# Scaled values of a head formed in halves, and one by one in the very last head, in the product-key layer of a two-layer graph network

## What was changed

After every fourth down product of a head VectorE forms four scaled values, in place of eight after the eighth. In the last head of the last tile it forms each one by itself. ScalarE waits for the group that its next diagonal needs. Every group costs VectorE one wait for its own last down product and one instruction. Down products, diagonals, up products and gathers stay what they were, in the same order.

```diff
--- before.py
+++ after.py
@@ -55,6 +55,7 @@
 TK = 8
 GPT = PH * TK
 AHEAD = 2
+HALF = TK // 2
 SLOTS = 23
 EPS = 1e-5
 CONSTANTS = 18
@@ -816,8 +817,10 @@
                         head_queries(t + 2, 0)
                     if more and h == 7:
                         score_exponentials(t + 1, 1 - k)
-                    act.wait_ge(s_vals, t * PH + (h + 1))
+                    part = 1 if t == T - 1 and h == PH - 1 else HALF
                     for g in range(TK * h, TK * h + TK):
+                        if g % part == 0:
+                            act.wait_ge(s_vals, (t * GPT + TK * h) // HALF + (g - TK * h) // part + 1)
                         act.wait_ge(s_slot, t * GPT + (g + 1 + SLOTS - 4))
                         act.activation(diag[g % 4], ident[:, :], ACT.Copy, scale=vals[:, g:g + 1]).then_inc(s_dg, 1)
                 if norm:
@@ -1326,9 +1330,11 @@
                         last = v.tensor_tensor_reduce(out=down, in0=xcur[k], in1=down, scale=1.0,
                                                       scalar=0.0, op0=ALU.mult, op1=ALU.add,
                                                       accum_out=inner[:, g:g + 1])
-                    link(last)
-                    v.scalar_tensor_tensor(vals[:, TK * h:TK * h + TK], inner[:, TK * h:TK * h + TK], 0.0,
-                                           soft[k][:, TK * h:TK * h + TK], ALU.max, ALU.mult).then_inc(s_vals, 1)
+                        if (g + 1) % part == 0:
+                            lo, hi = g + 1 - part, g + 1
+                            link(last)
+                            v.scalar_tensor_tensor(vals[:, lo:hi], inner[:, lo:hi], 0.0, soft[k][:, lo:hi],
+                                                   ALU.max, ALU.mult).then_inc(s_vals, 1)
                     if norm and h == 2:
                         mixer_variance(t + 2)
                     if norm and h == 3:
```

## What the kernel has to compute

```python
def _L1_ffn_ref(...):          # on layernorm(x), 1250 rows
    q = (x @ Wq + bq).reshape(-1, 8, 128)
    s1 = einsum('bhc,hnc->bhn', q[..., :64], keys[:, 0]); s2 = ...   # the other half, keys[:, 1]
    s1t, i1 = top_k(s1, 8); s2t, i2 = top_k(s2, 8)
    ...
    scores, best = lax.top_k(all_scores, 8)
    indices = take_along_axis(all_idx, best, axis=-1)     # row numbers
    w_d = w_down[indices]
    w_u = w_up[indices]
    inner = jnp.einsum('bd,bhkd->bhk', x, w_d)
    vals = jax.nn.relu(inner) * jax.nn.softmax(scores, axis=-1)
    out = jnp.einsum('bhk,bhkd->bd', vals, w_u)
```

## Baseline

| | |
|---|---|
| median of 3 runs | 1947.24 us (1945.03 to 1951.11) |
| the profiled execution's own time | 1946.17 us |
| its span in the profile | 1944.5 us |
| PE busy | 1707.4 us, 88% |
| DVE busy | 1268.7 us, 65% |
| ACT busy | 412.6 us, 21% |
| POOL busy | 931.8 us, 48% |
| gathers' queue (q0) | 348.17 MB, 47.0% of 16 engines' span |

### Its profile

One profiled execution on the slowest core, in us unless ns is written; L12 is line 12 of the kernel. 1 busy time (PEld: TensorE's weight loads), 2 busy tenths in 40 slices (PEclk: granted clock), 3 DMA queues, 4 the chain that ended last, 5 costly groups with the idle time before them and its releaser, 6 DMA issues.

```text
span 1944.5 us, 28428 instructions
## 1 busy us (share of the span) xinstructions
PE 1707.4 (88%) x8675; PEld 934.6 (48%) x8675; DVE 1268.7 (65%) x3337; ACT 412.6 (21%) x992; POOL 931.8 (48%) x1130
## 2 busy tenths in 40 slices
PE   5979999999789997999998689889898898989777
PEld 3328777877343443444445435434353443434332
DVE  4439888887465212820242897888878788897754
ACT  2100000000210120200122234333333333333222
POOL 1007666655301252000000577777777777777773
PEclk9979999999786798999999799999999999999999
DMA  4000000000402485200001699999999999999995
GB/s 154 0 0 2 2 2 2 2 2 2 141 1 76 105 195 101 87 0 0 0 0 66 253 393 408 409 409 409 409 409 408 408 394 409 401 396 410 402 410 229
DMA packets 118863, 384.42 MB, mean 198 GB/s; under 512 B 14189, under 2 KB 19693, under 8 KB 118747
## 3 DMA queue, kind: packets, MB, share of 16 engines
q0 software_dynamic: 97536, 348.17, 47.0%
q1 hardware_dynamic: 21210, 34.70, 5.1%
HBM read 368.73 MB, written 14.09 MB: 197 GB/s over the span
## 4 chain that ended last, share of the span: by engine, by line
PE 56%; DVE 13%; DMA 12%; issue 5%; POOL 4%; ACT 2%; DVEq 0%; POOLq 0%; SPq 0%; ACTq 0%
PE PS L1503 12%; PE PS L1794 11%; DMA ARENA<-in_L_ffn_w_dram,WREG 8%; PE PS L1489 5%; PE PS L1672 5%; DVE ARENA L1326 4%; PE PS L1586 3%; POOL ARENA L674 2%; PE PS L1608 2%; PE PS L1619 2%; PE PS L1553 2%; PE PS L1709 2%; PE PS L1660 2%; PE PS L1694 2%; PE PS L1682 2%
## 5 line engine op out<-in xcount | busy, mean ns | idle before, releaser
L674 POOL DMA_INDIRECT ARENA<-in_L_ffn_w_dram,WREG x416 | 410.1, 986 | 430.0 <-DVE WREG L1301 291.4
L1794 PE MATMUL PS<-ARENA 128*128 128x512 f32 x832 | 390.2, 619 | 80.2 <-ACT ARENA L822 80.2
L822 ACT ACTIVATE ARENA<-ident,WREG 128x128 f32<-128x128 f32 x640 | 231.4, 396 | 527.1 <-DVE WREG L1330 332.5
L596 POOL TENSOR_TENSOR XNT<-WREG,wparts 128x128 bf16 x400 | 217.1, 566 | 251.1 <-issue 141.5
L1794 PEld LDWEIGHTS PS<-ARENA 128*128 128x128 f32 x832 | 160.4, 197 | 286.8 <-issue 167.9
L1503 PEld LDWEIGHTS PS<-XNT,WREG 128*128 128x128 bf16 x2800 | 163.7, 98 | 36.1 <-issue 32.8
L1007 DVE TENSOR_SCALAR WREG<-iota,edgef,windows 128x1280 bf16<-128x1280 int16 x280 | 168.1, 655 | 16.4 <-PE PS L1503 16.1
L1503 PE MATMUL PS<-XNT,WREG 128*128 128x128 bf16 x2800 | 173.7, 219 | 0.0
L1326 DVE CUSTOM_DVE_ANT_0 ARENA<-wparts,ARENA 128x512 f32<-128x512 f32 x208 | 136.6, 690 | 45.7 <-DMA ARENA<-in_L_ffn_w_dram,WREG 45.3
L1326 DVE CUSTOM_DVE_ANT_0 ARENA<-edgef,ARENA 128x512 f32<-128x512 f32 x208 | 135.4, 690 | 35.3 <-DMA ARENA<-in_L_ffn_w_dram,WREG 35.1
L1794 PE MATMUL PS<-XNT,ARENA 128*128 128x512 f32 x224 | 109.4, 625 | 23.3 <-ACT ARENA L822 23.3
(11 more groups left out here) (354 smaller groups left out, 2319.5 us busy)
## 6 DMA issues: line engine op xcount, KB each, us to landing
ARENA<-in_L_ffn_w_dram,WREG POOLq DMA_INDIRECT x416, 11.6
ARENA<-in_L_ffn_W_dram SPq DMA_DIRECT2D x12, 512.0 KB, 5.0
WREG<-in_L_mix_w_qkv_T_dram SPq DMA_DIRECT2D x1, 3072.0 KB, 10.2
X<-in_x_dram SPq DMA_DIRECT2D x1, 2560.0 KB, 11.0
norm_rows<-XN SPq DMA_DIRECT2D x10, 256.0 KB, 3.2
stream_rows<-X SPq DMA_DIRECT2D x10, 256.0 KB, 2.1
X<-stream_rows SPq DMA_DIRECT2D x10, 256.0 KB, 4.5
out_dram<-X SPq DMA_DIRECT2D x9, 256.0 KB
```

The source lines that it names most:

```text
L596: return pool.tensor_tensor(ohd[o].rearrange("p (q c) -> p q c", q=4), eq32[:, ds(b * WIN, WIN)].unsqueeze(1).to_broadcast([P, 4, WIN]), w ...
L674: pool.indirect_dma_start(slot[n % SLOTS], None, d["L1_ffn_w"], bass.IndirectOffsetOnAxis(ap=rowid[k][:, g:g + 1], axis=0)).then_inc(s_gat ...
L822: act.activation(diag[g % 4], ident[:, :], ACT.Copy, scale=vals[:, g:g + 1]).then_inc(s_dg, 1)
L1794: last = mm(bank(6 + k), diag[g % 4], slot[(t * GPT + g) % SLOTS][:, D:2 * D], start=g == 0, stop=g == GPT - 1)
```

## Expected

The prediction took the gathers (DMA at 409 GB/s) to set the pace where the change acts. From 1947.2 us it took 7 for the tail and 3 for the start, giving 1937 us, range 1931 to 1942.5.

## Timing with the edit

Run time went down by 0.50%.

| | before | after |
|---|---|---|
| median | 1945.78 us (17 runs, with the three told ahead) | 1935.60 us (17 runs, 1932.53 to 1942.96) |
| ratio | | 0.9950, 95% interval 0.9938 to 0.9961 |
| the profiled execution's own time | 1946.17 us | 1932.53 us |
| span | 1944.5 us | 1930.8 us |
| DVE busy | 1268.7 us | 1281.8 us |

The change takes about 10 us off, 0.5% (0.39 to 0.62%). The forecast was 1937 us. The profiled execution after is its fastest run, so its 13.7 us overstate the gain: its first gather starts 4.0 us earlier (1074.02 against 1078.03 us), which lies ahead of the changed code.

What follows compares the result with a forecast made beforehand.

Steps and rivals of the forecast that it cites:

- Gathers set the pace in mid-stage: Last stage, steady stretch: gathers bound it, DMA share 1.03 at 409 GB/s, an estimated 1.28 us per gather.
- The tail, 7 us: End of kernel: seven of eight up products run between landings, about one follows the last diagonal; 7 to 8 us off.
- The start, 2 to 4 us, counted as 3: Stage start: GpSimd's two waits for slots, 7.06 and 2.42 us, shrink by 2 to 4 us together, kept to the end.
- the fifth product free the first slots: Stage start: fifth product frees the first slot group; with halves GpSimd's first wait ends about 1.7 us sooner.
- the second wait shrinks as well: Stage start: GpSimd's second wait for slots, 2.42 us, also gets shorter; both waits together 2 to 4 us.
- The added scalings cost nothing: VectorE: one more scaling per head, seven in the very last, 0.18 us each, fit its idle time; no cost.
- The low clock as the way to lose: Last two heads: low-clocked TensorE queues up, tail gains nothing, VectorE work delays gathers 2 to 5 us: 1951 us; slower 0.04.

## Afterwards

### Why the prediction was right, and which of its steps missed

**Main cause.** The change saves about 10 us, and most of them lie behind the last gather (7.7 of the 9.7 us that the two traces show from the first gather to the end). From the start of the last down product to the end the kernel took 13.7 us before and 6.0 after. Before, the last head's eight scaled values came after its eighth down product, so all eight up products followed (8.85 us); after, one followed (1.14 us). Changing just the last two heads (halves, then one by one), and leaving the other 78 as they were, gave 5.95 us and took 4.7 us off the time (2.9 to 6.4). The smaller part lies ahead: with halves in all heads but those two, the way from the first gather to the last down product took 851.3 us, against 854.4 and 854.6 in the two kernels with eight together up to there, and 852.8 in the kernel before. By the time of whole runs that part is 1.6 us, from a loss of 0.4 to a gain of 3.3, so it is not shown to be more than nothing; the traces put it at 1.5 us with that kernel and at 2.0 us with the whole change. The forecast of 7 and 3 us off came out as 7.7 and 2.0 us in the traces; that the sum fits so well is in part luck, as the two errors cancel.

**Gathers set the pace in mid-stage: right.** From the first gather to the last down product it took 851 to 855 us with eight together or in halves. The gain comes where gathers are not running at full rate.

**The tail, 7 us: right in size (7.7), incomplete in its condition.** The prediction counted only the products of the last head. With the last head one by one and all others eight together the tail was 8.8 us, not 6.0, and the kernel gained 0.18% only (0.08 to 0.29). There TensorE ran 16 products back to back, 14.02 us, from the scaled values of the head before. A product takes 0.88 us and a slot lands every 1.25 us, so each landing leaves TensorE 0.37 us to catch up, and the 7 us of eight products released at once can't be worked off within the last eight landings. Halves in that head as well, with the 78 before it untouched, brought the tail to 5.95 us. Halves and single values are thus one mechanism at the end, not two that add up: halves everywhere, with none one by one, left four products and 8.5 us. The prediction counted halves for the start of the stage only; that the change has them in the head before the last too, and so has the tail that was forecast, was luck.

**The start, 2 to 4 us, counted as 3: right in sign, two of its steps wrong, its size open.** The prediction had the fifth product free the first slots, and made 1.7 us of it. It is the first product that does: 23 slots less 20 gathers leave three free, GpSimd waits for four, and in both traces its gather starts 2.88 us after the first product. So the first wait fell by what the values came sooner, 2.5 us (7.06 to 4.59), and not by 1.7. The other step that failed is "the second wait shrinks as well". It was 2.42 us before and 3.27 after, and between 3.2 and 3.4 us in every kernel that starts with halves; but two kernels that start with eight together, in the code of before, had 3.47 and 3.48. Only the kernel with every value by itself had a shorter one than 2.42 us (1.11). It ends when TensorE has done head 0's products, the scores (1.13 us) and a later tile's mixer output (3.70 us), in this order and without a gap, and then head 1's first product; values that come sooner do not move that order. TensorE began it 2.6 us sooner, counted from the first gather (26.55 against 29.18 us), but its first eight products took 9.68 us against 8.59. The granted clock differed there:

```profile
1107.20:1110.00 2.80, 2.79 (x4) 1.24 (x5) 2.51 (x11) 1.23 (x4) 0.00 (x0) 0.50 0.12 47
1110.00:1115.80 5.80, 5.80 (x16) 2.41 (x14) 5.33 (x18) 1.61 (x5) 4.49 (x5) 0.99 0.66 200
```

```profile
1100.50:1104.00 3.50, 3.43 (x4) 1.52 (x5) 3.32 (x13) 1.29 (x5) 0.55 (x1) 0.50 0.83 331
1104.00:1110.20 6.20, 6.20 (x15) 2.41 (x13) 6.02 (x23) 2.19 (x6) 4.67 (x6) 0.86 0.76 261
```

The last but two numbers are the clock. Before (first fence), TensorE had the lower of its two levels (0.50) for 2.8 us and then almost the full clock (0.99); after (second fence) it had the lower one for 3.5 us and 0.86 in the next six. In the two other kernels that start with eight together these products took 10.13 and 10.16 us, with 0.50 and then 0.80 and 0.81. So 1.5 us of the lead were left at the second wait's end (42.6 against 44.1 us from the first gather) and 2.0 at the last down product, from one trace each. Against the other two (854.6 and 854.4 us to the last down product) the lead would be 3.6 to 3.8 us, so its size is known to some 2 us only.

**The added scalings cost nothing: only just.** VectorE did have room. But GpSimd's gather instruction grew from 0.986 to 1.003 us in the mean, 11 us over 640, and the rate from 1140 to 1900 us fell from 406 to 403 GB/s. It cost no time that can be seen, because GpSimd had just that much to spare. Before, it stood longer than 0.35 us between two gathers 14 times from 1140 to 1900 us, and its transfers queued up: from 1740 to 1900 us the median from issue to landing was 13.2 us. After, it did so not once, and the median there was 7.1 us. An instruction of 1.003 us and the gap of 0.30 us make 1.30 us per gather, and in both kernels a down product followed every 1.31 us (from the 101st to the 577th). So the change has used up the spare time of the engine that issues the gathers. With all heads one by one the mean was 1.071 us, the issue alone took 1.37 us per gather, and the kernel was 1.6% slower.

The Trainium skill (SBUF — State Buffer, Who interferes with whom) says that a VectorE instruction with two SBUF inputs contends with a GpSimd instruction that reads SBUF. The scaling is an instruction of two SBUF inputs, and the dose (87, 144 and 250 gathers over 1.05 us with 80, 166 and 640 scalings) agrees in direction. But the long gathers do not lie beside the scalings as such: after the change, from 1140 us on, 8 of the 143 gathers that ran beside a scaling were long. They lie beside down products that follow close on one another. Of the gathers with at least 0.8 us of down products beside them, 28 of 163 were long before, 85 of 183 after and 189 of 199 with every value by itself; of all others 55 of 435, 53 of 411 and 49 of 398. So the added long gathers lie where down products follow close on one another, and are the more frequent the more scalings stand between these. What lengthens them there, such contention or the moment at which a down product then starts, is not shown.

**The low clock as the way to lose: it did not come.** The windows of the end, before and after:

```profile
1930.00:1942.00 12.00, 8.83 (x16) 3.55 (x16) 1.81 (x6) 2.88 (x8) 0.00 (x0) 0.86 0.00 1
```

```profile
1920.00:1926.00 6.00, 5.93 (x14) 2.17 (x12) 4.10 (x15) 1.84 (x5) 0.00 (x0) 1.00 0.46 182
```

After the change TensorE's granted clock was 1.00 from 1904 us to the end of its work, the higher of its two levels. It was not fed one slot at a time either: the second half of the head before gave it four products at 1916.07 us, about when the last head began, and from there it ran almost without a gap (busy 5.93 of 6.00 us from 1920 on) until the last product. So the case that the prediction feared did not arise, and what the clock would do in it stays open. Before, the clock was 0.86 from 1930 to 1942 us, where TensorE had stood idle for 2.9 us ahead of the last eight products:

```profile
1932.18 4.54 PE L1794 MATMUL PS<-XN,ARENA 128*128 128x512 f32 x6 [2.87 <-ACT ARENA L822]
```

Those eight took 8.85 us there and 7.15 us at a clock of 1.00 in the kernel with halves in all but the last two heads: some 1.7 us of the tail's 7.7 is the clock, and the other 6 are seven products fewer.

### What to carry to other kernels

What stands behind the last transfer is paid in full even where transfers set the pace everywhere else, so group finely there, and also in the group before it: the consumer must have no backlog when the last pieces come. Before counting an earlier release as a gain, look at what the freed engine has next in its own order. Where another engine issues the transfers, check how much its issue time has to spare before adding many small instructions beside it: here it was some 0.02 us per gather (1.31 less 0.986 and 0.30), which 86 added instructions used up, and 560 cost 33 us.

### What the runs showed of the hardware

- GpSimd's gather instruction (128 rows of 4 KB) took 0.93 to 0.94 us when nothing lengthened it, with 0.30 us to the next, 524 KB per 1.24 us or 423 GB/s; the DMA engines moved at most about 410. The two lie 3% apart, so that lengthening the instruction from 0.986 to 1.071 us in the mean, with every scaling by itself, turned a stage bound by the DMA engines into one bound by the issue of gathers (381 GB/s).
- The same code up to the first gather ended between 1072.3 and 1080.4 us in eight traces. A difference of a few microseconds between two spans says little; the same stretch counted from a common event said more.
- TensorE's first eight products after the same idle time of 8.6 us took 8.59, 10.13 and 10.16 us in three traces of the same code up to there, with a granted clock of 0.50 in their first 2.8 to 3.7 us and 0.99, 0.80 and 0.81 in the rest.
